# Adding the residual of the last sums by an identity product in PSUM instead of on VectorE

**Profile.** How to read it: one execution, slowest core, us unless ns; L and a number is a source line. 1 busy time by engine, 2 the same in 40 slices (tenths; PEclk the granted TensorE clock), 3 DMA queues, 4 the chain that set the end, 5 groups by cost and what they waited for, 6 DMA issues and landing times.

```text
span 798.1 us, 17906 instructions
## 1 busy us (share of the span) xinstructions
PE 663.6 (83%) x4616; PEld 589.5 (74%) x4616; DVE 575.0 (72%) x2263; ACT 333.3 (42%) x814; POOL 465.4 (58%) x696
## 2 busy tenths in 40 slices
PE   2848989889898998988773679999999999999650
PEld 2636868768596877866573679999999999998440
DVE  1753488767767786757444758888878888888997
ACT  0314444253544444442311335656656666662000
POOL 7782999846370726445374772777767767770000
PEclk9958998999989898998765699999999999998555
DMA  5300010143343334122236683656566656667884
GB/s 174 116 5 21 1 53 2 56 137 123 122 138 105 121 108 152 60 101 82 71 111 173 220 288 102 195 180 193 179 184 192 189 182 199 187 198 227 284 288 157
DMA packets 71275, 113.23 MB, mean 142 GB/s; under 512 B 12208, under 2 KB 55128, under 8 KB 70904
## 3 DMA queue, kind: packets, MB, share of 16 engines
q1 hardware_dynamic: 48842, 67.60, 28.4%
q0 software_dynamic: 16768, 40.72, 14.4%
q10 hardware_dynamic: 5568, 3.76, 1.5%
HBM read 61.78 MB, written 51.65 MB: 142 GB/s over the span
## 4 chain that ended last, share of the span: by engine, by line
PE 47%; DVE 16%; SPq 11%; POOL 9%; issue 7%; DMA 5%; ACT 3%; ACTq 0%; DVEq 0%; POOLq 0%
PE bank L1380 10%; SPq L677 4%; SPq L680 3%; PE bank L1440 3%; DVE yt L1353 2%; DMA xr<-xs 2%; PE bank L1422 2%; PE bank L1518 2%; PE bank L1483 2%; PE bank L1519 2%; POOL TS L383 2%; PE bank L1614 2%; PE bank L1608 2%; PE bank L1610 2%; PE bank L1609 2%
## 5 line engine op out<-in xcount | busy, mean ns | idle before, releaser
L775 POOL DMA_INDIRECT xs<-rowbuf,slot_i x160 | 158.7, 992 | 147.0 <-DVE slot_i L1250 99.9
L799 POOL DMA_INDIRECT ytok<-ysb,yidx x168 | 161.2, 960 | 72.2 <-issue 46.2
L1312 DVE TENSOR_TENSOR hl_l<-bank,hl_h 128x256 fp32r<-128x256 f32 x208 | 77.5, 415 | 20.8 <-ACT hl_h L810 19.1
L810 ACT CAST hl_h<-bank 128x512 fp32r<-128x512 f32 x104 | 61.0, 587 | 44.7 <-PE bank L1380 37.0
L1380 PE MATMUL bank<-ident,xr 128*128 128x128 f32 x416 | 64.7, 280 | 10.4 <-DMA xr<-xs 5.9
L942 ACT ACTIVATE glu<-bank 128x256 f32<-128x256 f32 x104 | 40.1, 386 | 68.4 <-PE bank L1614 67.8
L1608 PE MATMUL bank<-wx,hl_h 128*128 (+1 forms) x208 | 68.0, 327 | 0.0
L1630 PE MATMUL bank<-wx,a_h 128*128 (+1 forms) x208 | 63.7, 306 | 0.5 <-DVE h L1332 0.5
L1318 DVE TENSOR_TENSOR act_t<-bank,glu 128x256 f32<-128x256 f32 x104 | 44.2, 425 | 26.4 <-ACT glu L942 25.6
L1612 PE MATMUL bank<-wx,hl_l 128*128 (+1 forms) x208 | 58.9, 283 | 3.3 <-DVE hl_l L1312 3.3
L1614 PE MATMUL bank<-wb,hl_l 66*128 (+1 forms) x208 | 59.7, 287 | 0.0
(11 more groups left out here) (383 smaller groups left out, 1906.3 us busy)
## 6 DMA issues: line engine op xcount, KB each, us to landing
xr<-xs SPq DMA_DIRECT2D x168, 144.0 KB
yt<-ytok SPq DMA_DIRECT2D x32, 384.0 KB
xd<-rowbuf SPq DMA_DIRECT2D x8, 640.0 KB, 3.6
xr<-xd SPq DMA_DIRECT2D x20, 256.0 KB
patch_sb<-in_patches_dram SPq DMA_DIRECT2D x8, 384.0 KB, 4.1
out_dram<-ot ACTq DMA_DIRECT2D x32, 96.0 KB
ytok<-ysb,yidx POOLq DMA_INDIRECT x168
xs<-rowbuf,slot_i POOLq DMA_INDIRECT x160
```

Source lines behind the costliest of these rows:

```text
L775: pool.indirect_dma_start(out=xs[turn // GT], in_=rowbuf[turn % 2][:, t, :], in_offset=None, out_offset=bass.IndirectOffsetOnAxis(ap=slot_ ...
L799: pool.indirect_dma_start(out=ytok, in_=ysb[:, n % SLOTS_Y, j, :], in_offset=None, out_offset=bass.IndirectOffsetOnAxis(ap=yidx[:, n % SLO ...
L810: nc.scalar.copy(dst, src).then_inc(S[name], 1)
L1312: v.tensor_tensor(hl_l[rows, q % 2, cols], XT[q % 2][rows, cols], hl_h[rows, q % 2, cols].bitcast(F32), ALU.subtract)\
```

**Old kernel.**

| what | value |
|---|---|
| median of the runs | 805.03 us |
| the profiled execution's own time, its span | 799.9 us, 798.1 us |
| share of the span: PE, DVE, ACT, POOL | 83%, 72%, 42%, 58% |
| last products of the expert blocks | end just after 728.1 us |
| first and last sum (L1353) begin at | 728.68 us, 793.36 us |
| last piece of the last store | issued up to 796.5 us |
| 715 to 799 us: moved by the loads of `yt`, by the stores | 15.04 MB, 3.76 MB |
| DMA share, rate, 770 to 780 us | 0.88, 286 GB/s |
| PEclk and PE busy, 734 to 735 us | 0.50, 1.00 of 1.00 us |
| PEclk and PE busy, 736 to 740 us | 0.50, 4.00 of 4.00 us |
| PEclk and PE busy, 408 to 412 us (128-row fp32 products) | 0.50, 4.00 of 4.00 us |
| PEclk and PE busy, 412 to 416 us (the same products go on) | 0.95, 3.10 of 4.00 us |
| PEclk, 56 to 59 and 59 to 62 us (products of 7, 128 and 65 rows) | 0.50, 0.50 |

**Reference program.**

```python
h = h + _L0_attn_ref(_layernorm(h), ...)
...
# ffn, per token t: 4 routed experts, weights w_full, plus the shared expert
act = up * gt * w_full[:, :, None]
y = jnp.einsum('teh,ehd->td', act, Wd) + w_full @ bd
y = y + sh @ sWd + sbd
h = h + y
```

**Change tried.** VectorE's third addition, that of `h2`, goes; TensorE accumulates `ident` times `h2` onto the bias product in the same half bank, and the semaphore that VectorE waits for is set by that second product.

```diff
@@ add_up, VectorE
                 own.link(v.tensor_tensor(rows[:, 0:2, :], rows[:, 0:2, :], rows[:, 2:4, :], ALU.add))
                 own.link(v.tensor_tensor(o, rows[:, 0, :], rows[:, 1, :], ALU.add))
-                own.link(v.tensor_tensor(o, o, h2[:, k, :], ALU.add))
                 dve.wait_ge(S["bias_done"], 2 * (k // BT) + k % BT // 2 + 1)
                 b = bank[(k // 2) % 6]
                 v.tensor_tensor(o, o, b[:, k % 2 * D:(k % 2 + 1) * D], ALU.add).then_inc(S["sum_ready"], 1)
@@ TensorE
                 at(pe, "sum_ready", BT * (n - 2))
                 for t in range(BT):
                     k = n * BT + t
-                    ins = mm(bank[(k // 2) % 6][:, k % 2 * D:(k % 2 + 1) * D], wt[:, n % 2, t * P:(t + 1) * P], bdn[0:ES, :], start=True, stop=True)
+                    o = bank[(k // 2) % 6][:, k % 2 * D:(k % 2 + 1) * D]
+                    mm(o, wt[:, n % 2, t * P:(t + 1) * P], bdn[0:ES, :], start=True, stop=False)
+                    ins = mm(o, ident[:, :], h2[:, k, :], start=False, stop=True)
                     if t % 2:
                         ins.then_inc(S["bias_done"], 1)
```

**Outcome.** Slower: a run takes 0.77% more time than it did.

The kernel became slower: 812.93 us (median of 9 runs, 808.96 to 823.65) against 806.66 us for the kernel before (9 runs); the ratio is 1.0077, 95% interval [1.0045, 1.0108]. Forecast were 796.5 us and a range of 793.5 to 803.5 us.

What follows compares the result with a forecast made beforehand. The prediction took the DMA, at 1.49 us a tile, to bound the last stage, ending 10 us sooner, with some of that lost to TensorE at half clock: 796.5 us, 8.5 us less than 805.03, range 793.5 to 803.5 us.

Steps and rivals of the forecast that it cites:

- the price of the added product: TensorE, last stage: identity product priced like a bias product; four tiles take 3.7 us at full clock, 6.9 at half.
- The clock: TensorE, last stage: mixed 17- and 128-row products hold or regain full clock for much of it, allowing a twelve-tile lead.
- The gain: Last stage: 16 us off VectorE, but the DMA limits the end to about 788 us, 10 us sooner than 798.1.
- The start that the forecast took: Last stage: loads and stores begin at about 724.4 us, so the last load lands near 784 us.
- the transfers: Last stage: 18.8 MB of loads and stores at 316 GB/s take 59.5 us, or 1.49 us a tile.
- VectorE set the pace before: After 728 us in the kernel before: VectorE sets the pace at 1.64 us a tile, nearly all busy.
- its pace would be near 1.24 us a tile: Last stage: without the residual's addition, VectorE's own pace would be 1.24 us a tile.
- VectorE would then wait for the DMA: Last stage after the change: the DMA, at 1.49 us a tile, comes in before VectorE's 1.24 us.
- The way to the slower side: Clock stays at 1.2 GHz from 733 us, TensorE paces at 1.7 us a tile: 806 us; slower by over 0.5%: 0.03.

**Why the prediction was wrong.**

**What decided it.** The change made TensorE the pacemaker of the last stage at 8.34 us for four tiles, 2.09 us a tile, where VectorE had needed 1.64 us before. The main cause is that it made a bias product with 17 rows and an identity product with 128 rows alternate. With the very same products in another order (four bias products, then four identity products) the kernel took 803.82 us, ratio to the kernel before 0.998 [0.9946, 1.0015], where the change as made took 812.93 us, ratio 1.0077 [1.0045, 1.0108]. With the bias product padded to 128 rows and the alternation of bias and identity products kept it took 803.59 us, ratio 0.9976 [0.9943, 1.001].

**The step that failed: the price of the added product.** The prediction took a block of four tiles as 1.56 + 1.56 + 0.61 = 3.7 us at the full clock and at most 6.9 us at half clock, by giving the identity product the time of a bias product among its like. It measured 4.60 and 8.34 us: 0.52 us a product in place of 0.39, 0.94 us in place of 0.73. The row that the price was taken from showed eight equal instructions in a row; in the new order each one follows one of another shape. Where each kind stands among its like (four bias products, then four identity products) the price held: 3.43 and 6.57 us a block. Each change of the number of rows costs 0.195 us at the full clock: 3.03 us a block with none, 3.43 with two, 3.82 with four, 4.60 with eight; at half clock it costs 0.295 us (6.57 us with two, 8.34 with eight). The weight load shows where it goes: it stood idle for 14.5 and 15.1 us in the stage ahead of the two kinds of product, up to 0.4 us a time, so it no longer ran under the product before; with both products at 128 rows it began 0.16 us ahead of its product, without idle time. The Trainium skill, page "TensorEngine Tiling (Array Packing)", section "Key Properties", says that switching the tiling mode drains TensorE; the same page lists tiles of 32 rows beside the whole array of 128 rows. The trace agrees with such a rule: with both products at 128 rows the starts are 0.33 us apart, against 0.52. That a product of 17 rows runs in another mode here, and that the cost is this drain and not another one of a change of shape, no run shows.

**The clock: this step missed too.** The prediction took it that the mixture of products with 17 and with 128 rows holds or regains the full clock for much of the stage. With the alternation it fell from 1.00 to 0.50 12 us after the first bias product and never came back, though TensorE was shown busy for 59.00 of 59.00 us; with each identity product sent to the other half of its bank, still alternating, it fell after 4 us. With fewer changes of the row count (the same products grouped by four or by two, or the bias products padded to 128 rows) it stayed at 1.00 for 24 us and more, and fell in or right after a stretch in which TensorE waited. So the changes of the row count bear on it, but not they alone: the kernel before, with two changes a block and only 17-row products beside its transposes, lost the full clock about 4 us after its first bias product, without a gap. What the clock follows stays open. The Trainium skill, page "TensorE: Matmul & The Clock Gate", section "Part 1: The HAM clock gate", ties the full clock to sustained matmul activity. The trace agrees only if the busy time of the profile isn't taken for that activity: 4.00 of 4.00 us busy stood beside 0.50 in every window from 752 to 808 us. By the times of the blocks, it took both losses to make the kernel slower; no run has one without the other throughout. At the full clock the alternating block is 1.15 us a tile, under what the DMA or VectorE need; at half clock with the products grouped, they took 2.86 + 2.72 us and the transposes 0.99 us, 6.57 us a block or 1.64 us a tile, which is just VectorE's old pace.

**The gain was over-estimated, too.** The prediction counted 10 us, with the DMA as the next limit at 316 GB/s (59.5 us for 18.8 MB). With the residual left out altogether, nothing added on TensorE, the DMA moved 295 GB/s for 52 us and 149 GB/s in the last 9 us; from the first load to the start of the last sum it was 68.4 us. (The start that the forecast took, 724.4 us, also lay behind the first load of the kernel before, issued at 722.9 us.) The last stage shrank by 3.5 us, from 69.4 to 65.9 us, and the timed ratio was 0.9981 [0.9949, 1.0013]. So even an identity product that costs nothing would have brought 0.2 to 0.4%, and not the 1.1% of the forecast; the best order measured, two bias products and then two identity products, had a ratio of 0.9957 [0.9922, 0.9992]. The term that was too small is that of the transfers, 59.5 us; whether their rate or the eight slots for the loads sets it, no run separates.

**What held.** That VectorE set the pace before, that its pace would be near 1.24 us a tile, and that VectorE would then wait for the DMA, all show in the traces (with TensorE ahead, the sums start 1.25 us apart, and VectorE waits for loads for 7.9 us when nothing is added on TensorE). The way to the slower side that the prediction named was the one that came about: half clock for most of the stage and TensorE as the new pacemaker. It was priced at 1.7 us a tile and 806 us; it measured 2.09 us a tile and 812.93 us, and the chance of 0.03 for a slowdown of over 0.5% was too little.

**What stays open.** With VectorE's third addition put back beside the identity product the profiled stage was only 0.4 us longer, 77.7 us, but the timed ratio was 1.0141 [1.0111, 1.0172], above the 1.0077 of the change. The profiled execution was the quickest of five, at a mean granted clock of 0.872 against 0.861 to 0.864 in the others. Whether VectorE's work still counts in some executions, or the clock only fell sooner in those, the runs do not settle.

**What to carry to other kernels.**

A duration read from a row of equal products isn't the price of such a product between two of another row count: look for a place in the trace where the shapes alternate, and, if products with few and with many rows must be mixed, group them or pad the small one, and measure it. Before moving work off the engine that sets the pace, price both next limits, and take a queue's rate as the mean over the whole stretch with its tail, not as the rate of its best window.

**What the runs showed of the hardware that was not expected.**

- A product with 17 rows isn't cheaper than one with 128: in the fp32 shapes here, 192 columns, either starts 0.33 us after one of its like at the full clock and 0.64 us at half clock (17 rows: two in a row show 0.91 and 1.64 us, four 1.56 and 2.92 us; 128 rows: the starts of the padded kernel).
- Changing between 17 and 128 rows costs 0.195 us each time at the full clock and 0.295 us at half clock, and leaves the weight load idle for 0.2 to 0.4 us.
- TensorE was shown as busy without a gap for 59 us and was granted half clock all the while; the same eight products a block, grouped by their row count, ran at the full clock until TensorE had to wait. With only 17-row products beside the transposes, in the kernel before, the clock fell after about 4 us without a gap.
- The moment at which the clock falls isn't fixed by the order of the products: with alternating products it fell 12 us after the first bias product in two profiled executions, and 4 us after it in a third, whose identity products wrote to the other half of the bank.
